# Removing TensorE's wait for the layer norm ahead of each attention chunk

**Profile.** One profiled execution on the slowest core, in us unless ns is written; L12 is line 12 of the kernel. 1 busy time (PEld: TensorE's weight loads), 2 busy tenths in 40 slices (PEclk: granted clock), 3 DMA queues, 4 the chain that ended last, 5 costly groups with the idle time before them and its releaser, 6 DMA issues.

```text
span 5519.7 us, 45845 instructions; the slowest of 8 cores (5452.6 to 5519.7 us)
## 1 busy us (share of the span) xinstructions
PE 3451.7 (63%) x14380; PEld 1290.5 (23%) x14380; DVE 1683.7 (31%) x3093; ACT 1951.7 (35%) x2677; POOL 521.5 (9%) x916
## 2 busy tenths in 40 slices
PE   1257767566777756666655556666666767767762
PEld 1022222233444432222211111111111211211211
DVE  3222121233212223232313443333333232232226
ACT  0012222221222212222233335454554646647660
POOL 1100000000000000000012111111110111100110
PEclk9978778677777878888866576777777878778785
DMA  8632332111101112332310010101001110110100
GB/s 204 179 117 98 115 107 99 61 58 58 38 21 39 35 72 100 119 107 100 114 54 26 26 39 26 44 29 38 32 12 46 34 43 21 33 43 17 40 13 31
DMA packets 219359, 343.27 MB, mean 62 GB/s; under 512 B 88755, under 2 KB 119475, under 8 KB 219126
## 3 DMA queue, kind: packets, MB, share of 16 engines
q1 hardware_dynamic: 140198, 242.80, 13.3%
q0 software_dynamic: 25552, 80.76, 4.3%
q10 hardware_dynamic: 53376, 16.78, 1.3%
HBM read 260.60 MB, written 75.50 MB: 61 GB/s over the span
## 4 chain that ended last, share of the span: by engine, by line
PE 35%; ACT 19%; DVE 18%; DMA 13%; issue 11%; POOL 3%; DVEq 1%; ACTq 0%; SPq 0%; POOLq 0%
ACT arena_b L1267 9%; PE pc L723 5%; PE psQ L1069 4%; PE pc L1237 4%; DMA q_scr<-arena_b 4%; ACT k_sb L1267 4%; PE psQ L683 4%; PE psQ L1260 3%; PE pc L1059 2%; POOL arena_b L1276 2%; DVE stat L810 2%; PE psQ L1312 2%; PE psQ L1317 2%; DMA k_scr<-arena_b 2%; DVE arena_b L807 1%
## 5 line engine op out<-in xcount | busy, mean ns | idle before, releaser
L1267 ACT ACTIVATE arena_b<-psQ,negC 128x1024 bf16<-128x1024 f32 x792 | 863.9, 1152 | 451.4 <-PE psQ L1260 400.5
L683 PE MATMUL psQ<-arena_b 128*128 128x512 bf16 x2048 | 605.7, 453 | 264.8 <-ACT arena_b L699 174.5
L1237 PE MATMUL pc<-arena_b,v_sb 128*65 128x512 bf16 x1584 | 554.2, 435 | 100.9 <-POOL arena_b L1276 100.5
L1260 PE MATMUL psQ<-arena_b 64*128 64x512 bf16 x1528 | 345.8, 443 | 298.4 <-ACT arena_b L1267 199.6
L1323 DVE COPY arena_f<-psQ 64x512 f32<-64x512 f32 x64 | 43.7, 683 | 1390.4 <-PE psQ L1312 1390.4
L1267 ACT ACTIVATE k_sb<-psQ,negC 128x1024 bf16<-128x1024 f32 x360 | 416.7, 1158 | 22.5 <-PE psQ L1260 22.4
L1069 PE MATMUL psQ<-arena_b,k_sb 128*128 128x256 bf16 x2176 | 325.9, 300 | 156.2 <-DVE arena_b L839 148.9
L683 PEld LDWEIGHTS psQ<-arena_b 128*128 128x128 bf16 x2048 | 210.4, 110 | 610.8 <-issue 504.0
L723 PE MATMUL pc<-arena_b 128*128 128x512 bf16 x1024 | 266.6, 429 | 98.0 <-DMA arena_b<-wvT_s 50.0
L1276 POOL TENSOR_SCALAR_AFFINE_SELECT arena_b<-arena_b 128x512 bf16<-128x512 bf16 x352 | 207.8, 617 | 1135.0 <-ACT arena_b L1267 1130.1
L1069 PEld LDWEIGHTS psQ<-arena_b,k_sb 128*128 128x128 bf16 x2176 | 231.1, 107 | 265.5 <-issue 192.9
(11 more groups left out here) (170 smaller groups left out, 4013.3 us busy)
## 6 DMA issues: line engine op xcount, KB each, us to landing
arena_f<-x SPq DMA_DIRECT2D x64, 512.0 KB, 6.2
arena_f<-xs SPq DMA_DIRECT2D x64, 512.0 KB, 4.7
arena_b<-wkT_s SPq DMA_DIRECT2D x16, 1024.0 KB, 7.9
arena_b<-wqT_s SPq DMA_DIRECT2D x16, 1024.0 KB, 7.0
arena_b<-wvT_s SPq DMA_DIRECT2D x16, 1024.0 KB, 7.2
q_scr<-arena_b POOLq DMA_DIRECT2D x128, 128.0 KB, 2.2
xs<-arena_f POOLq DMA_DIRECT2D x32, 512.0 KB, 3.7
arena_b<-wkB_s SPq DMA_DIRECT2D x16, 1024.0 KB, 7.6
```

The lines of the kernel that those rows point to most:

```text
L683: p.op("tensor", lambda e_, b=bank, ws=wslot, dc=dc, ec=ec: e_.matmul(b.ap()[:, :], wbuf[:, ws, dc % 4, ec * 128:(ec + 1) * 128], lnxT[:, ...
L1237: p.op("tensor", lambda e_, hh=hh, kc=kc, h=h, att=att, pos=pos, kcnt=kcnt: e_.matmul(pb[4 + hh].ap()[0:65, :], v_sbB[:, kc, h, :], att, s ...
L1260: p.op("tensor", lambda e_, b=bank, hh=hh, ks=kslots[ksl], koff=koff, pr=pr: e_.matmul(b.ap()[:, :], ks[hh * 64:(hh + 1) * 64, koff:koff + ...
L1267: p.op("scalar", lambda e_, ap=AP2[pos % 3], half=half: e_.activation(ap[:, :, :], psQ.ap()[:, half * 1024:(half + 1) * 1024], AF.Exp, bia ...
```

**Starting point.**

| | before |
|---|---|
| measured time, median of 2 | 5500.3 us (5475.67 to 5524.93) |
| profiled execution, its own time | 5521.5 us |
| its span, on the slowest core (core 1) | 5519.7 us |
| PE busy | 3451.7 us (63%) |
| ACT busy | 1951.7 us (35%) |
| DVE busy | 1683.7 us (31%) |
| mean granted TensorE clock, cores 0 to 3 / 4 to 7 (medians) | 0.767 / 0.781 |
| chain that ended last: PE / ACT / DVE / DMA / issue | 35% / 19% / 18% / 13% / 11% |

**Reference program.**

```python
def attn_a(xn, w_q, w_k, w_v, w_o):          # one head of width 1024
    q, k, v = xn @ w_q.T, xn @ w_k.T, xn @ w_v.T
    scores = q @ k.T / sqrt(1024)
    att = softmax(where(causal, scores, -inf))
    return (att @ v) @ w_o.T

def ffn(xn):                                  # D=1024, M=64, INNER=16
    s = xn @ Win + bin_
    h = relu(s[..., None] * W1 + b1)
    g = (h * W2).sum(-1) + b2
    return g @ Wout + bout

x = x + attn_a(layernorm(x), ...)
x = x + ffn(layernorm(x))
x = x + attn_b(layernorm(x), ...)             # 16 heads of width 64
x = x + ffn(layernorm(x))
```

**Modification.** In `attn_part`, the wait of TensorE for `dve_pre` is taken out. `dve_pre` is VectorE's count at the end of `ffn_part1a` of the chunk before, that is after its second L839. `attn_part` is called with `dve_pre` for 15 of the 16 chunks. The waits in `ffn_part1b` for the two normalised halves, `("aff", 0)` and `("aff", 1)`, were covered by the one taken out and take effect now.

```diff
--- before.py
+++ after.py
@@ -1036,8 +1036,6 @@
             p.wait("tensor", qsem)
             if dve_pre is None:
                 p.wait("tensor", DVE)
-            else:
-                p.wait("tensor", DVE, dve_pre)
             exp_at = {}
             mask_at = {}
             AVB = [[pb[3].ap()[:, :], pb[4].ap()[:, :]],
```

**Effect.** The kernel now needs 0.74% less time.

The kernel with the wait removed takes 5451.96 us (median; 5488.01 us before), a ratio of 0.9926 with a 95% interval of 0.9903 to 0.9948. That is 0.0074 x 5488 = 41 us less (28 to 53 us); the ratio leaves out executions in which one die ran clearly slower than the other, so it is not quite the quotient of the two medians. Both intervals hold the forecast 36 us, the second one only just. The fastest of the 37 executions before and of the 38 after, 5472.76 and 5435.56 us, lie 37 us apart.

A forecast was written before the change was run, and what follows sets the result against it. TensorE was taken to set the pace inside chunks and VectorE's layer norm at chunk boundaries. Moving the scores and overlapping one L839 saves 2.4 us per boundary, 15 x 2.4 = 36 of 5500 us: predicted 5465 us, between 5425 and 5508.

The forecast's parts named there:

- the forecast 36 us: Whole kernel: 2.4 us saved at each of 15 chunk boundaries, 36 us of 5500.
- The wait is not removed, it moves to the transposes.: Chunk boundaries: TensorE's 148.9 us wait for layer norm moves from scores to transposes; only work beside VectorE is gained.
- The scores, 1.66 us per boundary: Chunk boundary: the 8 scores of key block 0 leave the path, 1.66 us, filling part of the 10.02 us hole.
- The overlap of one normalising instruction, 0.87 us: Chunk boundary: first eight transposes no longer wait for the second L839; each L839 takes about 0.87 us.
- The gain reaches the end.: After the boundary: VectorE and ScalarE work unchanged, next scores follow directly, so the gain reaches phase and kernel end.
- The strongest way to the other side: Phase's TensorE work: clock granted 0.05 less, about 49 us lost, kernel about 5513 us; little weight, no separate chance.
- The range: Kernel time between 5425 and 5508 us, mostly the spread of two earlier times; within 2%: 0.96.

**Why the prediction was right.**

The forecast was 5465 us, 36 us less than the 5500 us known then. The change brought 0.74% (0.52% to 0.97%), about 41 us, and in the phase itself about 34 us on cores of equal granted clock (30 us by a second profile of the changed kernel). The kernel came to 5452 us and not 5465 us mainly because the kernel before takes 5488 us over 37 executions, 12 us less than the two times known when the forecast was made. The main cause is that at each of the 15 chunk boundaries 2.47 us of work left the chain behind VectorE's layer norm. The time from the first of the two normalising instructions to the end of the second transposed copy fell from 6.20 to 3.73 us, 15 x 2.47 = 37 us.

- **"The wait is not removed, it moves to the transposes."** Right. TensorE's wait for the normalised rows went from 149.0 us, in front of the scores, to 112.1 us, in front of the transposes. A wait of 149 us in the list was never a gain of 149 us, because only 8 matmuls stood between it and the next instruction with the same need.
- **The scores, 1.66 us per boundary.** Right: with the scores ahead of the wait and the transposes held for both halves, the boundary was 1.55 us shorter.
- **The overlap of one normalising instruction, 0.87 us.** Right: with only that part, the boundary was 0.91 us shorter. Together 2.46 us, against 2.47 us for the whole change and 2.4 us forecast. The second copy was forecast 3.8 us after the first normalising instruction began, and it ended after 3.72 us.
- **"The gain reaches the end."** Nearly. The piece behind the copies, the first FFN matmul group (L949) up to VectorE's read of its result (L953), became longer: 1.9 us per boundary before, 2.26 us after, 5 us in all. The forecast had left this out. It appears whenever the scores run ahead of the wait (33.9 us in total with the scores alone moved, 29.1 us with the overlap alone). In the hole, the idle time in which TensorE waits for the layer norm, it is granted 0.50 of full speed, 1.2 GHz. Before, the 8 scores and 16 transposes ran in one piece of 3.6 us behind the hole, and on some boundaries the clock was back at full for the FFN matmuls. Two boundaries of the kernel before show it, one from the timeline of core 7 and one from that of core 1:
```profile
1485.69 1.03 PE L949 MATMUL pc<-arena_b,win_sb 128*128 128x256 bf16 x8 [1.05 <-DVE arena_b L941]
```
```profile
1520.80 1.86 PE L949 MATMUL pc<-arena_b,win_sb 128*128 128x256 bf16 x8 [1.05 <-DVE arena_b L941]
```
  Now only the transposes follow the hole, and the same 8 matmuls take 1.86 us as on core 1 there. Counted over the 15 boundaries of all 8 cores, they ran in 1.03 us at 46 of 120 boundaries before and at none of 120 after. With 0.83 us lost at each that is 15 x 46/120 x 0.83 = 4.8 us, nearly all of the 5 us. With the scores kept behind the hole it was 45 of 120, with the scores alone moved none. That the scores behind the hole are what brought the clock back is shown by this; whether by the length of the piece or otherwise was not tried.

  The lost time is passed on by ScalarE and VectorE, and not by TensorE's own matmuls. At the boundary of core 7 before with the fast L949 and at one of core 7 after with the slow one, TensorE waits some us later for an exponential that ScalarE computes behind the FFN's first activations:
```profile
1486.83 0.48 DVE L953 TENSOR_SCALAR arena_f<-pc,bin_sb 128x256 f32<-128x256 f32 x1 [1.40 <-PE pc L949]
...
1493.05 0.16 PE L1055 MATMUL psQ<-ones_colb,arena_b 128*128 128x1 bf16 x1 [3.64 <-ACT arena_b L1074]
```
```profile
1472.93 0.48 DVE L953 TENSOR_SCALAR arena_f<-pc,bin_sb 128x256 f32<-128x256 f32 x1 [2.23 <-PE pc L949]
...
1479.15 0.16 PE L1053 MATMUL psQ<-ones_colb,arena_b 128*128 128x1 bf16 x1 [1.86 <-ACT arena_b L1072]
```
  In both it goes on 6.22 us after L953 began. TensorE's slower matmuls after the boundary only shorten its wait there. That is why this wait fell from 47.9 to 35.6 us over the phase without a further gain.

  The attention work behind it moved within its noise: on the six cores of before whose clock was not lowered it took 563.0 us, and after the change 561.1 us in one profile and 564.3 us in another. So the 37.0 us gained up to the second transposed copies, less 5.5 us behind them, with 1.9 us from the attention work and 0.1 us from the rest, comes to 33.5 us with the first profile, and to 30 us with the second.
- **The strongest way to the other side, a lower granted clock for denser work.** It did not come, and its premise had the hole the wrong way round: in it the granted clock was 0.50, below the phase's mean. The phase was granted 0.80 before and after on cores that were not slowed. When the hole was filled with 480 additional matmuls, the clock of the phase rose from 0.81 to 0.87 and the phase became 4 to 9 us shorter, not longer.
- **The range.** The granted clock of 0.71 quoted for 1500 to 1700 us came from core 1, which in that execution ran under a lower clock than most cores. In a dense stretch, TensorE busy for all of 25 us, core 1 and core 7 of the kernel before show this (window; the clock stands third from the right):
```profile
1465.00:1490.00 25.00, 25.00 (x165) 15.94 (x164) 0.00 (x0) 5.22 (x11) 0.00 (x0) 0.81 0.00 1
```
```profile
1500.00:1525.00 25.00, 25.00 (x198) 17.05 (x196) 0.00 (x0) 6.61 (x15) 0.00 (x0) 1.00 0.01 1
```
  Core 1 was granted 0.81 and did 165 matmuls, core 7 was granted 1.00 and did 198, a ratio of 0.83. That is why the slowest cores of the two profiles differ by 68.7 us: in the phase core 1 of before took 60.7 us longer than core 7 of after, 34.9 us of it by the change and 25.9 us by the clock. The Trainium skill, "TensorE: Matmul & The Clock Gate", section "Seeing it yourself", describes a limiter that takes the whole die to 13/16 of the clock once a third core on it runs dense matmuls. The 0.81 agrees with 13/16, and in this profile all four cores of core 1's die have stretches at that level while the other four have none. Cores 2 and 3 have theirs not in this phase but from 4117 us on, as in this window of core 2:
```profile
4192.00:4216.00 24.00, 20.39 (x78) 4.75 (x78) 3.53 (x3) 21.01 (x22) 4.62 (x8) 0.81 0.03 6
```
  The groups of such stretches on core 0 begin at 539, 918, 1334 and 1540 us, on core 2 at 4117, 4496, 4911 and 5117 us, each 3577 or 3578 us later. This would be the same moment if the two had started that far apart, which the traces do not show. That it is this limiter, no run here shows.

The same page of the Trainium skill, "TensorE: Matmul & The Clock Gate", section "HAM oscillation — how this bites in real kernels", warns of idle gaps in TensorE's work, after which matmuls start at the lower clock. The traces agree that the hole ends at 1.2 GHz, and they put a small price on it here: 0.27 us per boundary came back at the copies when the hole was filled.

What stays open: the two timed comparisons give 41 us (28 to 53) and 54 us (35 to 72), the phase by two profiles of the changed kernel 30 to 36 us. The first interval holds all of that, the second only its upper end. The other three phases were not compared piece by piece, so a few us from elsewhere are not excluded.

**What to carry to other kernels.**

Before a wait is taken out of an in-order stream, look for the next instruction that needs the same thing: the gain is the work between the two, plus whatever a coarser wait had held that a finer one lets go, and not the wait's total. Look too at the waits that the removed one had covered; here a wait for the second half had hidden one for the first half, which was worth over a third of the gain (0.91 of 2.47 us). To size an effect of half a per cent, sum the pieces of the timeline at equal granted clock over all cores, since the spans of two slowest cores can differ by twice the effect.

**What the runs showed of the hardware.**

- Filling TensorE's wait at the chunk boundaries with 32 repeated matmuls each raised the granted clock of the phase from 0.81 to 0.87, yet the chain up to the second transposed copy gained only some 0.3 us per boundary. In the 9.4 us from the first score to the first transpose the clock was 0.80 with the hole filled and 0.50 without it (windows, the clock third from the right; first the filled one, then the changed kernel):
```profile
1445.40:1454.80 9.40, 6.36 (x41) 4.65 (x39) 7.74 (x15) 0.86 (x3) 1.08 (x2) 0.80 0.50 187
```
```profile
1458.60:1468.00 9.40, 1.94 (x9) 1.03 (x7) 7.76 (x15) 0.86 (x3) 1.08 (x2) 0.50 0.47 164
```
  The mean clock of a phase therefore says nothing of its length unless one knows whether it was granted on the chain or beside it.
- Behind the filled wait, after pauses of 3.11, 0.20 and 1.05 us with 16 transposes among them, TensorE was at half speed again: the FFN's 8 matmuls took 1.86 us there and 1.03 us at full clock. Only at 3 of 120 boundaries did they run in 1.03 us.
- Where the 8 score matmuls had moved ahead of the wait, the FFN's 8 matmuls behind the copies ran at half speed at all 120 boundaries instead of at most of them. On average that cost 0.35 us per boundary, a seventh of what the move and the overlap brought.
